# Layer norm applied after the gate projection, and rows normalised again where they are used, in an attention and expert kernel

**Profile.** The page is one execution under the profiler, slowest core; times in us unless marked ns, Lnnn a source line. Parts: engine busy times, 40 slices in busy tenths (PEclk is TensorE's granted clock), DMA queues, the critical chain, the costliest instruction groups (busy, mean ns, idle before and its releaser), DMA issues.

```text
span 1890.5 us, 53361 instructions
## 1 busy us (share of the span) xinstructions
PE 1844.1 (98%) x20422; PEld 1675.4 (89%) x20422; DVE 1399.4 (74%) x4092; ACT 1228.5 (65%) x3354; POOL 1003.3 (53%) x1506
## 2 busy tenths in 40 slices
PE   5899999999999999999999999999999999999998
PEld 2489899999999998999999999999999999998987
DVE  7688887777777776666766776676676788788886
ACT  4566666666676666666666666666666666666664
POOL 0144437786767763343343333433442767776774
PEclk9999999999999999999999999999999999999999
DMA  9645302434343422445455445446443132323222
GB/s 262 217 169 187 133 23 69 148 101 149 116 143 111 148 72 96 140 158 184 146 163 177 153 153 195 147 147 194 155 145 105 57 114 87 107 89 102 88 75 65
DMA packets 158603, 249.91 MB, mean 132 GB/s; under 512 B 27280, under 2 KB 112528, under 8 KB 158352
## 3 DMA queue, kind: packets, MB, share of 16 engines
q1 hardware_dynamic: 134688, 150.79, 24.2%
q0 software_dynamic: 23664, 95.70, 15.8%
HBM read 151.54 MB, written 94.90 MB: 130 GB/s over the span
## 4 chain that ended last, share of the span: by engine, by line
PE 93%; DMA 1%; DVE 0%; ACT 0%; POOL 0%; issue 0%; SPq 0%; POOLq 0%; DVEq 0%
PE d_bank L696 19%; PE d_bank L748 15%; PE d_bank L734 13%; PE d_bank L723 12%; PE d_bank L709 9%; PE d_bank L764 9%; PE d_bank L822 6%; PE d_bank L809 3%; PE d_bank L780 2%; PE d_bank L832 2%; DMA d_x<-queued_rows 1%; PE d_bank L769 1%; PE d_bank L791 1%; POOL d_probs L1351 0%; ACT d_probs L893 0%
## 5 line engine op out<-in xcount | busy, mean ns | idle before, releaser
L1351 POOL TENSOR_SCALAR d_probs<-d_probs,d_inverse 128x512 f32<-128x512 f32 (+3 forms) x1024 | 551.2, 553 | 689.6 <-DVE d_inverse L1028 689.3
L893 ACT ACTIVATE d_probs<-d_probs,d_bias 128x512 f32<-128x512 f32 (+3 forms) x1024 | 562.7, 552 | 154.2 <-DVE d_bias L1022 154.2
L1022 DVE CUSTOM_DVE_ANT_0 d_probs<-d_bank,mask 128x512 f32<-128x512 f32 (+3 forms) x1024 | 430.0, 485 | 1.5 <-PE d_bank L734 1.4
L696 PE MATMUL d_bank<-d_xnt,wqk_all 128*128 128x512 f32 x1536 | 404.4, 399 | 0.6 <-PEq L146 0.6
L696 PEld LDWEIGHTS d_bank<-d_xnt,wqk_all 128*128 128x128 f32 x1536 | 271.1, 188 | 51.2 <-issue 0.7
L748 PE MATMUL d_bank<-d_probs_t,d_v 128*64 128x128 f32 x5120 | 307.8, 275 | 0.1
L748 PEld LDWEIGHTS d_bank<-d_probs_t,d_v 128*64 128x64 f32 x5120 | 276.9, 137 | 16.8 <-issue 5.0
L734 PE MATMUL d_bank<-d_ks,d_qs 64*128 64x512 f32 (+3 forms) x3072 | 273.3, 323 | 4.7 <-issue 3.0
L734 PEld LDWEIGHTS d_bank<-d_ks,d_qs 64*128 64x128 f32 x3072 | 241.0, 186 | 21.0 <-issue 4.5
L723 PEld LDWEIGHTS d_bank<-ident_r,d_probs_moved 64*128 64x128 f32 x5120 | 221.0, 135 | 26.0 <-issue 26.0
L723 PE MATMUL d_bank<-ident_r,d_probs_moved 64*128 64x64 f32 x5120 | 235.4, 245 | 3.6 <-POOL d_probs L1351 3.5
(11 more groups left out here) (126 smaller groups left out, 2162.9 us busy)
## 6 DMA issues: line engine op xcount, KB each, us to landing
queued_rows<-d_zeros SPq DMA_DIRECT2D x79, 256.0 KB, 2.4
d_x<-queued_rows SPq DMA_DIRECT2D x79, 256.0 KB, 3.9
routed_rows<-d_y SPq DMA_DIRECT2D x79, 256.0 KB, 2.8
expert_rows<-d_w SPq DMA_DIRECT2D x32, 384.0 KB, 3.1
a_x_in<-in_L_attn_x SPq DMA_DIRECT2D x16, 512.0 KB, 8.3
xn_rows<-a_xn SPq DMA_DIRECT2D x16, 512.0 KB, 4.9
d_normal<-xn_rows SPq DMA_DIRECT2D x32, 256.0 KB, 3.3
d_base<-in_L_attn_x SPq DMA_DIRECT2D x32, 256.0 KB
```

Source lines behind the costliest of these rows:

```text
L696: last = pe.matmul(to[:, :], wqk[:, n % PAIRS, "qk".index(kind), wa, k, :], xnt[n // PAIRS % 2][:, xb, k, :], start=first, stop=(k == KD - ...
L893: act.activation(part, part, ACT.Exp, bias=bias[:, i, h:h + 1], scale=-1.0, accum_out=total[which][:, at % 4:at % 4 + 1]).then_inc(exp_don ...
L1022: dve.tensor_tensor_reduce(out=probs[:, i, h, 0:cols], in0=bank(f"s{fill}", u, h)[:, at * P:at * P + cols], in1=mask[:, T - cols:T], scale ...
L1351: pool.tensor_scalar(part, part, inverse[which][:, at % 4:at % 4 + 1], 1.0, ALU.mult, ALU.mult).then_inc(norm_done, 1)
```

**Old kernel.**

| view of the profile | value |
|---|---|
| median of 3 runs | 1892.07 us (1892.02 to 1893.59) |
| span of the profiled execution | 1890.5 us |
| PE busy | 1844.1 us, 98% |
| DVE busy | 1399.4 us, 74% |
| ACT busy | 1228.5 us, 65% |
| POOL busy | 1003.3 us, 53% |
| store of normalised rows by the front | 16 issues, 512.0 KB each |
| loads of x by the front | 16 issues, 512.0 KB each |
| POOL normalisation of the probabilities | 1024 instructions, 551.2 us |

**Computes.**

```python
xn = layernorm(x)                               # x: 16 x 512 x 256, float32
q, k, v = xn @ Wq, xn @ Wk, xn @ Wv             # 16 heads of 64
wei = softmax(causal(q @ k.T * 64 ** -0.5))     # per block of 512 tokens
attended = heads(wei @ v) @ Wo + bo
gates = sigmoid(xn @ gate_w + gate_b)           # 16 experts
values, indices = top_k(gates, 2); values /= sum(values)
routed = sum(values * expert_mlp[indices](xn))  # silu(xn @ wg) * (xn @ wu) @ wd
out = x + attended + xn + shared_mlp(xn) + routed
```

**Modification.** The front transposes x as it was loaded (from the second block on) and no longer normalises it. Each of the two slices of the gate weights has the column means over all of D taken off, so that the products with x need only the token's 1/deviation, which VectorE multiplies in afterwards, before the bias. The gate product of 128 tokens goes to one of four strips of 32 PSUM partitions: 8 matmuls of 128 tokens for each block in place of 2 of 512; ScalarE takes one 128x128 tile and one transpose turns all four strips back. Mean and 1/deviation of all tokens are kept. Nothing is stored to DRAM by the front; x has six buffers. GpSimd takes two of the low halves of the weights. In the stream both reads come from x: GpSimd normalises the block for the transposes and the residual, VectorE the rows for the scatter.

```diff
-        DEEP = 4
+        def both_types(name, shape):
+
+            at = nc.sbuf_base
+            return sb(name, shape), nc.alloc_sbuf_tensor_at(f"a_{name}_r", shape, F32R, offset=at)
+
+        DEEP = 6
         ident = sb("ident", [P, P])
-        x_in = [sb(f"x_in{r}", [P, QT, D]) for r in range(DEEP)]
-        xn, turned = [], []
-        for r in range(DEEP):
-            at = nc.sbuf_base
-            xn.append(sb(f"xn{r}", [P, QT, D]))
-            turned.append(nc.alloc_sbuf_tensor_at(f"a_turned{r}", [P, QT, D], F32R, offset=at))
+        x_in, x_in_r = zip(*[both_types(f"x_in{r}", [P, QT, D]) for r in range(DEEP)])
+        xn, xn_r = both_types("xn", [P, QT, D])
...
+        STRIP = P // QT
+        gate_c = sb("gate_c", [P, KD, STRIP])
+        even = sb("even", [P, P])
...
+                        sp.wait_ge(stats_done, b - DEEP + 1)
+                        sp.wait_ge(xt_ready, (b - DEEP + 1) * KD)
...
-                def store(b):
-                    sp.wait_ge(xn_done, b + 1)
-                    sp.dma_start(dram["xn"][b], xn[b % DEEP][:, :, :]).then_inc(xn_stored[b % DEEP], DMA)
...
-                for b in range(1, DEEP):
+                for b in range(1, 4):
                     load_x(b)
-                for b in range(B):
-                    store(b)
-                    if b < len(loads):
-                        sp.dma_start(loads[b][1], loads[b][0]).then_inc(stage_loaded[b], DMA)
-                    if b + DEEP < B:
-                        load_x(b + DEEP)
-                    if b == len(loads):
-                        for n, name in enumerate(("wg", "wu", "wd")):
+                for n in range(B - 4):
+                    if n < len(loads):
+                        sp.dma_start(loads[n][1], loads[n][0]).then_inc(stage_loaded[n], DMA)
+                    load_x(n + 4)
...
+                for n in range(ON_VECTOR, HERE):
+                    view, parts = loads[n][1:]
+                    pool.wait_ge(stage_hi, n + 1)
+                    pool.tensor_tensor(parts[LO], view, parts[HI].bitcast(F32), ALU.subtract).then_inc(stage_used, 1)
...
+                    act.activation(al[b % 2][:, :], lg_ps[b % 2][:, 0:P], ACT.Copy).then_inc(al_done, 1)
...
+                def invert(b):
                     dve.wait_ge(std_done, b + 1)
-                    dve.reciprocal(rstd[b % 2][:, :], std[b % 2][:, :]).then_inc(rstd_done, 1)
-                    if b >= DEEP:
-                        dve.wait_ge(xn_stored[b % DEEP], b // DEEP * DMA)
-                        dve.wait_ge(xt_ready, (b - DEEP + 1) * KD)
-                    dve.wait_ge(rstd_done, b + 1)
+                    dve.reciprocal(moments[:, of(b), 1], std[b % 2][:, :]).then_inc(rstd_done, 1)
+
+                def normalise_first():
+                    dve.wait_ge(rstd_done, 1)
                     for q in range(QT):
-                        last = dve.tensor_scalar(xn[b % DEEP][:, q, :], x_in[b % DEEP][:, q, :], mean_var[b % 2][:, q, 0:1],
-                                                 rstd[b % 2][:, q:q + 1], ALU.subtract, ALU.mult)
+                        last = dve.tensor_scalar(xn[:, q, :], x_in[0][:, q, :], moments[:, q, 0:1], moments[:, q, 1:2],
+                                                 ALU.subtract, ALU.mult)
                     last.then_inc(xn_done, 1)
 
+                def centre():
+                    dve.wait_ge(made, 7)
+                    dve.wait_ge(summed, 1)
+                    dve.tensor_tensor(gate_c[:, :, 0:E], gate_w[:, :, :],
+                                      lb_ps[1][:, None, 0:E].broadcast_to([P, KD, E]), ALU.subtract).then_inc(centred, 1)
+
                 def take_logits(b):
+                    source = lb_ps[b % 2][:, 0:P].rearrange("p (q e) -> p q e", q=QT)[:, :, 0:E]
+                    dve.wait_ge(lb_ready, b + 1)
+                    if b:
+                        dve.wait_ge(rstd_done, b + 1)
+                        dve.tensor_tensor(gates[:, of(b), :], source, moments[:, of(b), 1:2].broadcast_to([P, QT, E]),
+                                          ALU.mult).then_inc(lg_out, 1)
+                        dve.wait_ge(lg_out, b + 1)
+                        source = gates[:, of(b), :]
+                    last = dve.tensor_tensor(gates[:, of(b), :], source, gate_b[:, None, :].broadcast_to([P, QT, E]), ALU.add)
                     if b == 0:
-                        dve.wait_ge(const_loaded, 2 * DMA)
-                    dve.wait_ge(lb_ready, b + 1)
-                    dve.tensor_tensor(probs[:, b * QT:(b + 1) * QT, :], lb_ps[b % 2][:, :, 0:E],
-                                      gate_b[:, None, :].broadcast_to([P, QT, E]), ALU.add).then_inc(lg_out, 1)
+                        last.then_inc(lg_out, 1)
...
+                def sum_weights():
+                    for k in range(KD):
+                        last = pe.matmul(lb_ps[1][:, 0:E], even[:, :], gate_w[:, k, :], start=(k == 0), stop=(k == KD - 1))
+                    last.then_inc(summed, 1)
+
                 def transposes(b):
-                    pe.wait_ge(xn_done, b + 1)
+                    if b:
+                        pe.wait_ge(x_loaded[b % DEEP], (b // DEEP + 1) * DMA)
+                    else:
+                        pe.wait_ge(xn_done, 1)
                     if b >= 2:
                         pe.wait_ge(xt_out, (b - 1) * KD)
                     if b == 2:
@@ -301,29 +322,32 @@
                     for k in range(KD):
                         for q in range(QT):
                             last = pe.transpose(xt_ps[b % 2][:, k, q * P:(q + 1) * P].bitcast(F32R),
-                                                turned[b % DEEP][:, q, k * P:(k + 1) * P], keep["ident_r"][:, :])
+                                                (x_in_r[b % DEEP] if b else xn_r)[:, q, k * P:(k + 1) * P],
+                                                keep["ident_r"][:, :])
                         last.then_inc(xt_ready, 1)
 
                 def logits(b):
                     pe.wait_ge(xt_out, (b + 1) * KD)
+                    if b == 0:
+                        pe.wait_ge(centred, 1)
                     if b >= 2:
                         pe.wait_ge(al_done, b - 1)
                     for k in range(KD):
-                        last = pe.matmul(lg_ps[b % 2][0:E, :], gate_w[:, k, :], xt[b % 2][:, k, :], start=(k == 0),
-                                         stop=(k == KD - 1))
+                        for q in range(QT):
+                            last = pe.matmul(lg_ps[b % 2][q * STRIP:(q + 1) * STRIP, 0:P], gate_c[:, k, :],
+                                             xt[b % 2][:, k, q * P:(q + 1) * P], start=(k == 0), stop=(k == KD - 1))
                     last.then_inc(lg_ready, 1)
 
                 def logits_back(b):
                     pe.wait_ge(al_done, b + 1)
                     if b >= 2:
                         pe.wait_ge(lg_out, b - 1)
-                    for q in range(QT):
-                        last = pe.transpose(lb_ps[b % 2][:, q, 0:E].bitcast(F32R), al_r[b % 2][:, q * P:(q + 1) * P],
-                                            keep["ident_r"][0:E, 0:E])
-                    last.then_inc(lb_ready, 1)
-
-                pe.wait_ge(made, 6)
+                    pe.transpose(lb_ps[b % 2][:, 0:P].bitcast(F32R), al_r[b % 2][:, :], keep["ident_r"][:, :]
+                                 ).then_inc(lb_ready, 1)
+
+                pe.wait_ge(made, 8)
                 pe.wait_ge(const_loaded, 2 * DMA)
...
-                    sp.dma_start(normal[:, two, :].bitcast(F32), dram["xn"][b, :, two, :]).then_inc(normal_loaded, DMA)
+                    sp.dma_start(normal_in[:, two, :], x_src[b, :, two, :]).then_inc(normal_loaded, DMA)
...
-                    sp.dma_start(rows[s % 2][:, q, :], dram["xn"][s, :, q, :]).then_inc(rows_loaded[s % 2], DMA)
+                    sp.dma_start(rows[s % 2][:, q, :], x_src[s, :, q, :]).then_inc(rows_loaded[s % 2], DMA)
...
-                    pe.wait_ge(normal_loaded, (b + 1) * 2 * DMA)
+                    pe.wait_ge(normal_made, (b + 1) * QT)
...
+                def normalise_rows(s, part):
+                    dve.wait_ge(rows_loaded[s % 2], (s // 2 + 1) * QT * DMA)
+                    for q in (part * 2, part * 2 + 1):
+                        col = s * QT + q
+                        dve.tensor_scalar(rows[s % 2][:, q, :], rows[s % 2][:, q, :], moments[:, col, 0:1],
+                                          moments[:, col, 1:2], ALU.subtract, ALU.mult).then_inc(rows_made, 1)
...
+                    if u in SCATTER_AT:
+                        normalise_rows(*SCATTER_AT[u])
...
+                def normalise_x(b):
+                    pool.wait_ge(normal_loaded, (b + 1) * 2 * DMA)
+                    for q in range(QT):
+                        col = b * QT + q
+                        pool.tensor_scalar(normal_in[:, q, :], normal_in[:, q, :], moments[:, col, 0:1],
```

(132 more changed lines are left out.)

**After the run.** New time over old: 1.0296, so slower.

The changed kernel took 1947.35 us (median, 1946.53 to 1951.96) where the kernel before took 1892.57 us in the same comparison: a ratio of 1.0296 (95% interval 1.0283 to 1.0309), 54.8 us slower. The profiled execution has a span of 1945.8 us against 1890.5 us.

A forecast was written before the change was run, and what follows sets the result against it. TensorE was taken as busy almost without a gap from 84.4 us, the front as limited by DMA, later VectorE. 1892 - 22 (front) + 3 (stream normalisations) = 1873 us, 8 in 10 between 1864 and 1884.

The forecast's parts named there:

- The front, 22 us saved: Front before the stream: with fewer stores and less VectorE work it ends at 62 us, not 84.4, saving 22 us.
- DMA ceases to be the limit: Front: 8.4 MB of stores go, about 13 MB of loads remain, taking 45 us at 290 GB/s.
- TensorE's 64 us for strips one behind the other: Front: TensorE, starting near 11 us, ends near 64 us if the strips run in sequence, near 50 if they overlap.
- GpSimd's four normalisations, 1.6 us a block: Stream: GpSimd normalises four 128x256 tiles a block between two groups of probabilities, some 1.6 us.
- Who waits: Stream: second group of probabilities delayed, up to 0.5 to 1 us in each of 15 blocks, mostly hidden by TensorE's extra transposes.
- The gap of 0.57 us in GpSimd's order: Stream: GpSimd's idle time where the four normalisations were to go, between two groups of probabilities.
- 3 us for it and for VectorE's rows together: Stream: cost put on GpSimd's block normalisations and VectorE's row normalisations together, 3 us.
- VectorE's rows in slack: Stream: VectorE's 0.8 us in each of 32 units should mostly vanish in slack.
- The strongest way to slower: Front: 16 short gate passes a block take 3.4 us, not 1.9; front ends at 84 us, stream loses 10: 1902 us.

**Why the prediction was wrong.**

The main cause of the measured outcome: the stream's block normalisation on GpSimd, 4.85 us a block, at the place it was given. TensorE waits there 49.0 us in 14 waits, and behind the ten long ones it works on at half the clock. With nothing but that work moved ahead of the probabilities in GpSimd's order, where GpSimd had been idle for 5.7 us, the kernel took 1886.6 us in place of 1947.4; without any normalisation in the stream, 1869.8 us. So of 77.8 us that the stream's normalisations cost (54.8 slower, against 23.0 faster without them), 60.1 go when the place is changed. Place and duration act together, so this is not the place's alone: with a product put for the subtraction in the same place (0.55 us in place of 1.21 for each) the kernel took 1896.2 us, and with VectorE doing the work ahead of its next split 1892.6 us.

**The front, 22 us saved: the size was right, the working only in part.** The forecast was that DMA ceases to be the limit, that VectorE loses most of its normalisations and comes to about 42 us of work, and that the front ends near 62 us. It ended at 58.8 us, 25.6 us earlier than before. VectorE was busy 42.8 us from 5 to 58 us, where it had been 61.5 us from 5 to 84 us. But DMA ceased to be the limit only late: from 20 to 40 us its engines were as full as before (share 1.14 and 292 GB/s, against 1.08 and 289), and only from 40 to 58 us did the share fall to 0.44. The step that was too careful was TensorE's 64 us for strips one behind the other: a block's 16 gate passes took 0.64 to 0.68 us in the last three blocks, where four passes of 512 columns took 1.89 before, although as many columns pass. In eleven of the 16 blocks they took 1.08 us; the granted clock stood at 0.50 from 30 to 50 us. The strips overlap, as the Trainium skill, "TensorE: Matmul & The Clock Gate", Part 3, says of tiles in different columns of the array; the trace agrees with its 0.64 against 1.89 us. The kernel without normalisations in the stream shows what the front's gain alone is worth, 23.0 us, so the forecast 22 was right.

**GpSimd's four normalisations, 1.6 us a block: the size was wrong by three.** They took 1.21 us each, 4.85 us a block. The forecast's 0.4 us each has no source of its own; it is near GpSimd's other scaling, that of the probabilities, which took 0.47 us for 128x256 with products alone. With the subtraction exchanged for a product and all else kept, they took 0.55 us, and the kernel 1896.2 us: the subtraction made the difference. With one of the two operands read from a tile made a constant they still took 1.13 us and the kernel 1940.1 us, so that operand did not.

**Who waits: the step that failed first.** The forecast looked at the second group of probabilities, which comes later in GpSimd's order, and counted on TensorE's transposes of x in that unit to hide the delay. But those very transposes consume what GpSimd makes. In the kernel before their data came by a load that was long done, and they waited for nothing. The gap of 0.57 us in GpSimd's order, on which the forecast counted, was read at 182.7 us of the kernel before, in a unit that turns no block; in the unit that turns one, GpSimd stood idle for 5.66 us and then, from 242.67 us on, scaled both groups without a gap. In the changed kernel GpSimd begins at 231.03 us, and TensorE is ready at 231.34. Nearly the whole of the work becomes a wait, of whatever size: with a product in place of the subtraction the four took 2.2 us and the second turn still waited 1.83 us. The forecast named 3 us for it and for VectorE's rows together; the waits alone were 49.0 us. This step would have failed with the size near right: at 0.55 us each the kernel took 1896.2 us, 26.4 us more than without the stream's normalisations.

**The clock behind the wait: not in the forecast at all.** Behind each of the ten waits of 4.1 to 5.0 us the next 40 matmuls took 3.4 to 4.5 us in place of 2.40, together 41.1 us in place of 24.0, and the granted clock read 0.50 in the stretch from 236 to 241 us. Behind the four waits of 1.1 to 1.6 us in the changed kernel's middle blocks other matmuls come first; the next six took 0.95 us, as in the kernel before, and the granted clock read 1.00. So each long wait cost more than its own length: 17.1 us on these groups of 40, and 0.3 to 0.5 us on nine of the ten turns themselves.

**VectorE's rows in slack: nearly held.** Without them the kernel was 6.5 us faster by the medians and 4.5 us by the ratios, with intervals that overlap; in the stretch of five blocks in which all of that work lies, 2.1 us can be seen.

**The strongest way to slower** was named in the wrong part: the front's short passes not overlapping with their weight loads, 3.4 us a block. They took 0.64 to 1.08 us, and all the loss is in the stream, where 10 us had been allowed.

What remains open: the normalisations in the better place still cost 11 us (1880.1 us with them and without the rows, against 1869.8 us without both, each against its own before). In the traces, whose spans lie 9.4 us apart, 4.8 us of it come before the first turn: GpSimd normalises the first block from 67.07 us on, its first probabilities come later, and TensorE waits for them. Another 3.6 us come between the second and the seventh turn. TensorE waits 3.6 us at the turns in all and 6.2 us for probabilities, against 3.6 us for probabilities without the normalisations; how the rest comes about was not isolated. And why GpSimd's subtraction is slower than its product was measured, not explained.

**What to carry to other kernels.**

Work put on an engine that is idle on average is free only if its consumer is not already standing there: find in the timeline when the consumer is ready, and place the work so that it ends before that, not where the producer has slack on average. Here the same 4.83 us a block cost 60 us more in one place of the same engine's order than in another. A wait of TensorE of several microseconds is to be priced at more than its length, since what follows ran at half the clock. And take the duration of a new instruction from one with the same operations, not merely with the same shape and the same engine.

**What the runs showed of the hardware that was not expected.**

- GpSimd's tensor-scalar on 128x256 float32 took 1.213 us with subtract and multiply and both operands from a tile, 1.134 us with one of them a constant, and 0.548 us with two products and both from a tile. VectorE took 0.54 us for the subtract and multiply in the stream.
- The fall of the clock did not follow from the wait's length alone. In the kernel with two products, four turns in the first half each followed a wait of 1.54 us; behind the ones at 330.25 and 636.32 us the 40 matmuls took 2.40 us, behind the ones at 431.14 and 533.71 us 4.07 us. Over 431 to 436 us the granted clock was 0.66:

```profile
431.14 0.87 PE L819 MATMUL d_bank<-ident_r,d_normal 128*128 128x128 f32 x8 [1.54 <-POOL d_normal_in L1343]
431.95 4.07 PE L776 MATMUL d_bank<-d_probs_t,d_v 128*64 128x128 f32 x40
```

```profile
431.00:436.00 5.00, 4.86 (x50) 4.58 (x50) 1.55 (x3) 1.08 (x2) 4.23 (x8) 0.66 0.39 143
```

- Four strips of 32 columns cut a block's gate product from 1.89 us to 0.64 to 0.68 us in the shortest cases of both, at the same number of streamed columns.
